# New orders of the steps and drains in a fused attention loop, and a fourth head's mask written by ScalarE

## The edit

The order of the steps, the order in which VectorE and ScalarE drain them, and GpSimd's order are written out for each of the four heads. Scores of both halves stand side by side in three heads, the two products with the values in two. `SEEDED` goes from 3 to 4: in the fourth head too ScalarE writes the mask into `flow` ahead of the scores, where TensorE did it by a product of `tri_b` with the identity. The value drain (V, 3) comes before (Q, 2).

```diff
-        PERIOD = [[(Q, 0), (O, 1), (Q, 1), (Q, 2), (Q, 3), (K, 0), (O, 2), (O, 3), (K, 1), (O, 0)],
-                  [(Q, 0), (O, 1), (Q, 1), (Q, 2), (Q, 3), (K, 2), (O, 2), (O, 3), (K, 3), (O, 0)],
-                  [(Q, 0), (O, 1), (Q, 1), (Q, 2), (Q, 3), (V, 0), (V, 1), (O, 2), (O, 3), (V, 2), (O, 0)],
-                  [(Q, 0), (O, 1), (Q, 1), (Q, 2), (Q, 3), (V, 3), (O, 2), (O, 3), (O, 0)]]
+        PERIOD = [[(Q, 0), (O, 1), (Q, 1), (Q, 2), (K, 0), (Q, 3), (O, 2), (K, 1), (O, 3), (O, 0)],
+                  [(Q, 0), (O, 1), (Q, 1), (Q, 2), (K, 2), (O, 2), (Q, 3), (O, 3), (K, 3), (O, 0)],
+                  [(Q, 0), (O, 1), (V, 0), (Q, 1), (Q, 2), (V, 1), (O, 2), (Q, 3), (O, 3), (V, 2), (O, 0)],
+                  [(Q, 0), (O, 1), (Q, 1), (V, 3), (Q, 2), (Q, 3), (O, 2), (O, 3), (O, 0)]]
-        SEEDED = REP - 1
+        SEEDED = REP
```

TensorE's lists, one line a head (P = project, T = turn_probs, C = context, S = scores_ahead, VA = values_ahead, O = output):

```diff
 # the old list, all heads but those of the end
-h0: P(Q,0) O1 P(Q,1) P(Q,2) T0 P(Q,3) C0 T1 P(K,0) C1 O2 O3 S0 P(K,1) O0 S1
-h1: P(Q,0) O1 P(Q,1) P(Q,2) T0 P(Q,3) C0 T1 P(K,2) C1 O2 O3 S0 P(K,3) O0 S1
-h2: P(Q,0) O1 P(Q,1) P(Q,2) T0 P(Q,3) C0 T1 P(V,0) P(V,1) C1 O2 O3 S0 P(V,2) O0 S1
-h3: P(Q,0) O1 P(Q,1) P(Q,2) T0 P(Q,3) C0 T1 P(V,3) C1 O2 VA0 O3 S0 VA1 O0 S1
+h0: P(Q,0) O1 P(Q,1) P(Q,2) P(K,0) T0 T1 P(Q,3) C0 C1 O2 P(K,1) O3 S0 S1 O0
+h1: P(Q,0) O1 P(Q,1) P(Q,2) P(K,2) T0 O2 C0 T1 P(Q,3) C1 O3 P(K,3) S0 S1 O0
+h2: P(Q,0) O1 P(V,0) P(Q,1) P(Q,2) T0 P(V,1) O2 P(Q,3) T1 C0 C1 O3 P(V,2) O0 S0 S1
+h3: P(Q,0) O1 P(Q,1) P(V,3) T0 P(Q,2) C0 T1 P(Q,3) C1 VA0 O2 O3 S0 VA1 O0 S1
```

VectorE's lists in the same way (I = reciprocal of the row sums, A = add_output, D = drain, X = split of the context, M = maxima of the next head):

```diff
-h0: I0 A1 I1 D(Q,1) D(Q,2) D(Q,3) X0 X1 A2 A3 M0 D(K,1) A0 M1
-h1: I0 A1 I1 D(Q,1) D(Q,2) D(Q,3) X0 D(K,2) X1 A2 A3 M0 D(K,3) A0 M1
-h2: I0 A1 I1 D(Q,1) D(Q,2) D(Q,3) X0 D(V,1) X1 A2 A3 M0 D(V,2) A0 M1
-h3: I0 A1 I1 D(Q,1) D(Q,2) D(Q,3) X0 D(V,3) X1 A2 A3 M0 A0 M1
+h0: I0 A1 I1 D(Q,1) D(Q,2) D(Q,3) X0 X1 A2 D(K,1) M0 A3 A0 M1
+h1: I0 A1 D(Q,1) I1 D(Q,2) D(K,2) A2 X0 D(Q,3) X1 A3 M0 D(K,3) A0 M1
+h2: I0 A1 I1 D(Q,1) D(Q,2) D(V,1) A2 D(Q,3) X0 X1 A3 D(V,2) M0 A0 M1
+h3: I0 A1 D(Q,1) I1 D(V,3) D(Q,2) X0 D(Q,3) X1 A2 M0 A3 A0 M1
```

ScalarE (excerpt, fourth head and the beginning of the next group's first):

```diff
                         keep_turned(0)
                         keep_upper_context(0)
                         keep_turned(1)
                         keep_upper_context(1)
-                        keep_values(g + 1, 0)
+                        keep_values_now(0)
+                        seed_mask(0)
+                        round_output()
 # first head
-                    dequant(wo[:, h % 2, :], wo_i[:, h % 2, :], wo_made)
-                    dequant_q(g + (h + 2) // REP, (h + 2) % REP)
-                        keep_values(g, 1)
+                        round_kv()
+                        round_output()
+                        round_query()
+                        keep_values_before()
+                        seed_mask_before()
```

More of the change, by code:

```diff
@@ L499, in body @@
                     n = REP * g + h
-                    ahead = not (last and h == 3)
                     def q_part(table, source, into, ready, done, f):
@@ L536, in normalise, with output_scale, query_scale, key_scale @@
                         pool.tensor_tensor(pr, pr, rowinv[:, f, :].unsqueeze(2).broadcast_to([P, HB, P]), ALU.mult).then_inc(probs_done, 1)
-                    if h == 0 and not last:
-                        copy_scale(2, NH + 1 + g, k_scale_set)
-                    if ahead:
+                    def output_scale():
+                        if first and h == 0:
+                            return
+                        if not (first and h == 1):
+                            pool.wait_ge(dve_drained, drains_by(g, h - 1, (O, 3), first, last))
+                        pool.tensor_copy(so_now[:, h % 2:h % 2 + 1, :], so_cols[:, bass.ds(n, 1), :]).then_inc(so_set, 1)
+                    def query_scale():
+                        if not (last and h >= 1):
+                            copy_scale((h + 1) % 2, n + 3, q_scale_set)
+                    def key_scale():
+                        if not last:
+                            copy_scale(2, NH + 1 + g, k_scale_set)
+                    def value_scale():
+                        if not last:
+                            copy_scale(3, NH + NKV + 1 + g, v_scale_set)
+                    if last and h == 2:
                         q_cosine(0)
@@ L543, in body @@
                         q_sine(0)
[L544 to L551, removed]
+                        normalise(0)
+                        normalise(1)
@@ L552, in body @@
+                        output_scale()
                         q_add(0)
-                    if h == 3 and not last:
-                        k_add(0)
-                    if ahead:
                         q_sine(1)
                         q_add(1)
[L558 to L569, removed]
+                    elif last and h == 3:
+                        normalise(0)
+                        normalise(1)
+                        output_scale()
+                    elif h == 0:
+                        q_cosine(0)
+                        q_cosine(1)
+                        q_sine(0)
+                        key_scale()
+                        normalise(0)
+                        normalise(1)
+                        output_scale()
+                        q_add(0)
+                        q_sine(1)
+                        q_add(1)
+                        query_scale()
+                        value_scale()
+                    elif h == 1:
+                        q_cosine(0)
+                        q_cosine(1)
+                        q_sine(0)
+                        normalise(0)
+                        normalise(1)
+                        output_scale()
+                        q_add(0)
+                        q_sine(1)
+                        q_add(1)
+                        query_scale()
+                    elif h == 2:
+                        q_cosine(0)
+                        q_cosine(1)
+                        q_sine(0)
+                        q_add(0)
+                        normalise(0)
+                        k_cosine(0)
+                        normalise(1)
+                        q_sine(1)
+                        q_add(1)
+                        k_sine(0)
+                        k_cosine(1)
+                        query_scale()
+                        output_scale()
+                    else:
+                        q_cosine(0)
+                        q_cosine(1)
+                        q_sine(0)
+                        k_sine(1)
+                        normalise(0)
+                        q_sine(1)
+                        normalise(1)
+                        output_scale()
+                        q_add(0)
+                        k_add(0)
+                        q_add(1)
+                        k_add(1)
+                        query_scale()
@@ L744, in seed_mask @@
                             return
[L745 removed]
+                        if h == 3:
+                            act.wait_ge(v_kept, 2 * (g + 1) + f + 1)
+                        else:
+                            act.wait_ge(ctx_split, 2 * n + f + 1)
                         act.activation(per_seq(flow[f][:, :]), on_each_seq(tri), ACT.Copy).then_inc(mask_seeded, 1)
@@ L766, in body, with drain_key @@
                         drain_first(Q, n + 2)
[L767 to L771, removed]
+                    def drain_key():
+                        if not last:
+                            act.wait_ge(k_scale_set, g + 1)
+                            act.wait_ge(k_roped, 2 * g + 2)
+                            drain_first(K, g + 1)
@@ L772, in body, with drain_value, keep_values_now @@
+                    def drain_value():
+                        act.wait_ge(v_scale_set, g + 1)
+                        drain_first(V, g + 1)
+                    def keep_values_now(f):
+                        keep_values(g + 1, f)
+                    if last and h == 2:
+                        round_output()
+                        exps_now(0)
+                        exps_now(1)
+                        keep_turned(0)
                         keep_turned(1)
                         keep_upper_context(0)
-                    else:
+                        keep_upper_context(1)
+                    elif last and h == 3:
+                        round_output()
+                        exps_now(0)
+                        exps_now(1)
+                        keep_turned(0)
+                        keep_turned(1)
+                        keep_upper_context(0)
+                        keep_upper_context(1)
+                    elif h == 0:
+                        round_kv()
+                        round_output()
+                        round_query()
+                        keep_values_before()
+                        seed_mask_before()
+                        exps_now(0)
+                        drain_query()
+                        exps_now(1)
+                        keep_turned(0)
+                        keep_turned(1)
```

(220 more changed lines are left out.)

30 lines of the change are left out of this document (22 added, 8 removed).

## What the kernel has to compute

```python
w = (qw.astype(jnp.float32) - ZERO) * jnp.repeat(scales, GS, axis=0)   # GS = 128, for q, k, v and o
q = _apply_rope(q, cos, sin); k = _apply_rope(k, cos, sin)
k = jnp.repeat(k, rep, axis=1); v = jnp.repeat(v, rep, axis=1)         # rep = 4
scores = jnp.einsum('bhqd,bhkd->bhqk', q, k) / math.sqrt(HD)
scores = jnp.where(causal[None, None], scores, jnp.finfo(scores.dtype).min)
attn = jax.nn.softmax(scores.astype(jnp.float32), axis=-1)
ctx = jnp.einsum('bhqk,bhkd->bhqd', attn, v)
out = _dequant_matmul(ctx.reshape(b, s, NH * HD), qw_o, scales_o)
```

## The kernel as it stood

| | |
|---|---|
| time, median of 3 runs | 588.27 us (585.83 to 589.80) |
| profiled execution, its own time | 587.17 us |
| its span | 585.4 us |
| PE busy | 555.8 us, 95% |
| PE weight load busy | 431.2 us, 74% |
| VectorE (DVE) busy | 494.9 us, 85% |
| ScalarE (ACT) busy | 352.6 us, 60% |
| GpSimd (POOL) busy | 399.5 us, 68% |
| granted TensorE clock, mean | 0.987 |

### Profiler output for the unedited kernel

One profiled execution on the slowest core, in us unless ns is written; L12 is line 12 of the kernel. 1 busy time (PEld: TensorE's weight loads), 2 busy tenths in 40 slices (PEclk: granted clock), 3 DMA queues, 4 the chain that ended last, 5 costly groups with the idle time before them and its releaser, 6 DMA issues.

```text
span 585.4 us, 10320 instructions
## 1 busy us (share of the span) xinstructions
PE 555.8 (95%) x3058; PEld 431.2 (74%) x3061; DVE 494.9 (85%) x643; ACT 352.6 (60%) x923; POOL 399.5 (68%) x410
## 2 busy tenths in 40 slices
PE   5999979999999999999999999999999999997985
PEld 4545657888888788878888888888888878773442
DVE  2884457998999899989998999899989998977697
ACT  2142446666666676666666665766576666657594
POOL 3003286799779977997799779977997798741054
PEclk9999999999999999999999999999999999999699
DMA  9941244522452245124512451244123422100003
GB/s 276 224 110 36 57 124 127 126 55 56 127 126 56 54 125 125 54 54 125 130 49 61 135 135 41 69 135 123 54 57 123 105 53 59 37 0 2 1 1 143
DMA packets 38171, 51.91 MB, mean 89 GB/s; under 512 B 12100, under 2 KB 20452, under 8 KB 38148
## 3 DMA queue, kind: packets, MB, share of 16 engines
q1 hardware_dynamic: 35076, 45.89, 30.1%
q10 hardware_dynamic: 2592, 4.53, 2.4%
q0 software_dynamic: 480, 1.22, 0.6%
HBM read 28.55 MB, written 2.10 MB: 52 GB/s over the span
## 4 chain that ended last, share of the span: by engine, by line
PE 82%; DVE 6%; POOL 3%; issue 3%; ACT 2%; ACTq 1%; DMA 1%; DVEq 0%; SPq 0%; POOLq 0%
PE pair L1302 23%; PE pair L1303 23%; PE flow L1291 9%; PE flow L1419 9%; PE flow L1411 4%; PE pair L1243 4%; PE pair L1519 2%; DVE raw_v L1018 1%; PE flow L1296 1%; PE pair L1206 1%; PE flow L1243 1%; PE pair L1248 1%; POOL rope_c L580 1%; DVE ctx_lo L1039 1%; DMA swap_k<-raw_k 1%
## 5 line engine op out<-in xcount | busy, mean ns | idle before, releaser
L1032 DVE SCALAR_TENSOR_TENSOR accT<-pair,so_now,accT 128x1024 f32<-128x1024 f32 x125 | 157.3, 1275 | 13.7 <-PE pair L1303 13.0
L1018 DVE SCALAR_TENSOR_TENSOR raw_q<-pair,sc_now,raw_q 128x1024 f32<-128x1024 f32 x90 | 115.5, 1283 | 3.5
L536 POOL TENSOR_TENSOR probs<-probs,rowinv 128x512 f32<-128x512 f32 x64 | 66.7, 1042 | 66.9 <-DVE rowinv L1005 66.9
L1302 PE MATMUL pair<-ctx_hi,wo 128*128 128x512 f32 x256 | 104.9, 410 | 2.7 <-issue 1.5
L685 ACT ACTIVATE probs<-flow,negmax 128x128 f32<-128x128 f32 x248 | 87.4, 369 | 30.9 <-DVE negmax L983 30.8
L1302 PE MATMUL pair<-h_hi,wq 128*128 128x512 f32 x240 | 100.7, 420 | 1.7 <-ACT raw_q L728 1.7
L1303 PE MATMUL pair<-ctx_lo,wo 128*128 128x512 f32 x256 | 100.2, 391 | 0.0
L1303 PE MATMUL pair<-h_lo,wq 128*128 128x512 f32 x240 | 94.8, 395 | 0.0
L505 POOL TENSOR_TENSOR rope_s<-swap_q,consts 128x512 f32<-128x512 f32 x62 | 80.1, 1293 | 9.7 <-DMA swap_q<-raw_q 9.7
L517 POOL TENSOR_TENSOR qT<-rope_c,rope_s 128x512 f32<-128x512 f32 x62 | 79.4, 1281 | 4.4
L505 POOL TENSOR_TENSOR rope_c<-raw_q,consts 128x512 f32<-128x512 f32 x62 | 78.7, 1294 | 0.0
(11 more groups left out here) (230 smaller groups left out, 981.7 us busy)
## 6 DMA issues: line engine op xcount, KB each, us to landing
swap_q<-raw_q SPq DMA_DIRECT2D x62, 256.0 KB, 3.5
wq_i<-in_L_attn_qw_q SPq DMA_DIRECT2D x8, 1024.0 KB, 5.7
wo_i<-in_L_attn_qw_o SPq DMA_DIRECT2D x32, 256.0 KB, 2.7
swap_k<-raw_k SPq DMA_DIRECT2D x14, 256.0 KB, 3.6
wkv_i<-in_L_attn_qw_k SPq DMA_DIRECT2D x8, 256.0 KB, 3.8
wkv_i<-in_L_attn_qw_v SPq DMA_DIRECT2D x8, 256.0 KB, 4.0
out<-probsT SPq DMA_DIRECT2D x8, 256.0 KB, 2.0
stage<-in_x ACTq DMA_DIRECT2D x4, 256.0 KB, 4.4
```

The lines of the kernel that those rows point to most:

```text
L536: pool.tensor_tensor(pr, pr, rowinv[:, f, :].unsqueeze(2).broadcast_to([P, HB, P]), ALU.mult).then_inc(probs_done, 1)
L1018: dve.scalar_tensor_tensor(out=into, in0=flat(pair[pair_of(h, (kind, j), last)][:, :, :]), scalar=sc_now[:, scale_slot(kind, h), j:j + 1], ...
L1032: dve.scalar_tensor_tensor(out=a, in0=flat(pair[pair_of(h, (O, c), last)][:, :, :]), scalar=so_now[:, (h if c == 0 else h - 1) % 2, c:c + ...
L1302: pe.matmul(into[:, f, :], w, upper[:, half[f]], start=True, stop=False)
```

## On the chip

The edit cost 10.9% of the run time.

The changed kernel takes 653.33 us (median of 10 runs, 648.46 to 659.22) against 588.26 us (10 runs, 585.28 to 591.67): 1.109 times the time before, 95% interval 1.105 to 1.113. It is slower by 65 us, where 582.5 was forecast with a range up to 590.

What follows compares the result with a forecast made beforehand. TensorE was taken as the bound, VectorE close behind. About 1.5 us a group won, less 0.4 us for the seed and 0.2 to 0.4 us of other waits, nets 5 to 6 us in all: 582.5 us, between 576 and 590.

Steps and rivals of the forecast that it cites:

- Time can be won only where TensorE's own queue gets shorter: In the loop, TensorE is the bound with VectorE close behind, so only a shorter TensorE queue saves time.
- The strongest way to the other side: VectorE's drains hold PSUM pairs and delay maxima; every head stalls 0.5 us, near 596 us; slower by over 1%: 0.12.
- Three things get shorter, 1.5 us a group: On TensorE: fewer f32 block switches 0.6, fourth head's mask products 0.45, earlier value drain about 0.45 us a group.
- every switch between f32 blocks and 512-column steps: On TensorE, the first step after an f32 block costs 0.09 us extra; seven fewer blocks save 0.6 us a group.
- the two mask products: The fourth head's two mask products leave TensorE, 0.22 us each, saving 0.45 us a group.
- the delay of the value transposes: Value transposes wait about 0.45 us for VectorE's last value drain, which now comes one or two steps earlier.
- Net 0.7 to 0.9 us a group: Gain left per group after the fourth head's seed wait and the side-by-side waits; 5 to 6 us in all.
- The second seed of the fourth head: Second scores there wait for a ScalarE seed behind the copy of the second values, costing 0.4 us.
- such a wait in the first head: Second transposition comes about 1 us earlier against its normalisation; with the third head's second P V, 0.2 to 0.4 us.

## Afterwards

### Why the prediction was wrong

The forecast was 582.5 us, faster by about 1%, with 576 to 590 as the range; the kernel took 653.33 us against 588.26.

**The main cause.** In the second head of each group ScalarE's rounding of the output weights was moved from the head's start to its end. SyncE waits for that rounding before it issues the next load of output weights, and its list goes on only then: the 1 MB load of the next group's query weights, the swap for the query's rotation and two more loads all left late. The large load went out 1.9 us ahead of TensorE's need of it instead of 15.6; TensorE stood 6.0 us in the group read here (42.6 us over seven groups) and then ran ten products at half its clock, 1.9 us more. Moving that one rounding back, with all else of the change kept, gave 597.27 us; moving it late in the kernel before, with nothing else changed, gave 640.05 us. With the rounding late but the large load issued ahead of the wait the kernel took 613.24 us. A group took 65.5 us in the changed kernel, 60.2 with the load ahead and 58.0 with the rounding early: of the 7.5 us that the late rounding in the second head costs in each, 5.3 go when the large load is issued ahead of the wait, half clock in it, and 2.2 stay with the swap and two more loads still behind it. That the swap alone makes these 2.2 was not shown. The same move in the fourth head cost 5 us more (592.22 us with both roundings early, 3.9 us above the kernel before). So 56, 5 and 4 us make the 65.

**"Time can be won only where TensorE's own queue gets shorter."** True of the kernel before, but it was read as if the bound stayed where it was. The step that failed most is one that was not made: the sum puts ScalarE's moved rounding and SyncE's wait for it at nothing, and they cost 61 of the 65 us. Of ScalarE's reordered list I priced only the seed, and I did not ask who waits for each operation that moves. SyncE's list was not in the diff. The strongest way to the other side, VectorE holding PSUM pairs, 596 us, named the wrong engine: with both roundings early no wait of TensorE for VectorE is listed between 120 and 478 us, ahead of the last group.

**"Three things get shorter, 1.5 us a group."** One of the three is not there. The forecast took 0.09 us off for every switch between f32 blocks and 512-column steps that the new order saves, 0.6 us a group. But that 0.09 us is the end of the block's own time: eight scores with the dearer step behind them take 0.89 us, sixteen joined 1.79 us. Its count was off too: the old order has 6 blocks in the fourth head and not 7, so six fall away. They brought nothing: all f32 blocks of a group take 19.16 us before, in 21 blocks, and 19.2 us with both roundings early, in 15. The other two hold: the two mask products went, 0.45 us, and the delay of the value transposes, 0.48 us before (250.03 due, 250.51 started), shrank to 0.08 at most: with both roundings early they start at 249.35, 0.97 us behind the start of the block of eight ahead of them, where eight scores take 0.89.

**"Net 0.7 to 0.9 us a group."** This term had the wrong sign: with both roundings early a group is 57.5 us where it was 57.0. Beside the missing 0.6 us the waits were mis-sized. The second seed of the fourth head, taken as 0.4 us, cost 0.7 us (254.64 where 253.92 was due), more than the 0.45 us that both seeds save. With GpSimd's first normalisation moved up, a group is 57.5 us with the seed and 57.1 with the mask product put back. And the first transposition of the fourth head waits for GpSimd's normalisation, 0.57 us there (244.67 where 244.10 was due), 0.37, 0.70 and 0.34 us in the three groups behind: GpSimd's new order puts the key's sine product, 1.3 us, ahead of it. I had looked for such a wait in the first head only. With the first half's normalisation moved up the same wait stood at the second half. Another 0.2 us stands ahead of the third head's first transposition. Over three groups in a row such late starts add up to 1.4 us a group with both roundings early and to 0.6 us in two groups of the kernel before. So +0.8 us of waits and -0.45 us of mask products: the 0.4 us that a group is longer.

The last group is longer too, by the traces: from its last turn of values to the products behind the loop 53.0 us before (481.24 to 534.28), 55.7 with both roundings early (481.65 to 537.36). The forecast had no term for that group, and why it is longer was not worked out. Ahead of the first group's values that trace is 2.1 us shorter (138.98 and 136.90). So even without the late roundings the change brings nothing: 592.22 us is 0.2 to 0.9% above the kernel before.

The Trainium skill, "DMA: Bandwidth & Descriptors", section "Issuing engines are not separate DMA queues", says that all transfers run on the same 16 engines and interleave, whoever issues them. This trace agrees with the interleaving: issued right behind the 1 MB load, a query's swap lands in 7.7 us, where it took a median of 3.5 in the kernel before. All transfers of the loop are issued by SyncE, so no run here shows the part on several issuing engines. The Trainium skill, "TensorE: Matmul & The Clock Gate", Part 1: The HAM clock gate, says that the engine's default state is throttled and activity releases it, at one of two rates only. This trace agrees: products of one shape stand either 0.43 or 0.23 us apart, and the clock granted, a mean over a window, is 0.82 across the hole, 0.54 behind it and 1.00 on either side.

### What to carry to other kernels

Before an engine's list is reordered, write down for every operation that moves who waits for its semaphore, the engine that only issues transfers first of all: a load stands behind every wait ahead of it in its issuer's list, needed by that load or not. A late release may cost nothing on the engine whose list was changed and show only a head later: here the moved rounding takes 0.6 us, and TensorE stood 6.0 us for it at the next head's start. Put large loads ahead of waits that do not concern them, and read gains of a tenth of a microsecond only after the idle time of every engine has been seen again: here 0.6 of the 1.5 us a group that was forecast was a block's own time read as a switch, and the rest met 1.4 us of late starts a group.

### What the runs showed of the hardware

A hole of 6.0 us cost TensorE more than itself: the granted clock was 0.54 over the 5 us behind it, and ten products ran at 0.43 us instead of 0.23, 1.9 us more. With the load issued ahead of the wait TensorE still stood up to 1.8 us at a time, and there the granted clock over 120 to 480 us stayed 1.00. The first product behind a block of f32 products held the queue 0.31 to 0.32 us and not 0.23, behind blocks of four, eight and sixteen alike, so it pays to read a block's cost to the second product behind it: 0.89 us for eight, 1.79 for sixteen.
